# Local attention: who stores the segments, where the residual is summed, and when the merge's pieces are loaded

**Trace summary.** How to read it: one execution, slowest core, us unless ns; L and a number is a source line. 1 busy time by engine, 2 the same in 40 slices (tenths; PEclk the granted TensorE clock), 3 DMA queues, 4 the chain that set the end, 5 groups by cost and what they waited for, 6 DMA issues and landing times. The chain is left out here.

```text
span 2229.3 us, 34778 instructions
## 1 busy us (share of the span) xinstructions
PE 1478.8 (66%) x11466; PEld 1120.4 (50%) x11466; DVE 1344.5 (60%) x3139; ACT 865.0 (39%) x1589; POOL 498.2 (22%) x486
## 2 busy tenths in 40 slices
PE   5998399860788659548874424588739999960162
PEld 2555288750465458425652313477627777750041
DVE  4553587644577557646756776766556666659610
ACT  3553166540466422326655901222235554520020
POOL 0000343203000037430004001677600000000275
PEclk8999599985899859869995565699959999965586
DMA  2000333323322121323210003011130000050054
GB/s 58 22 1 5 70 77 85 76 41 63 86 73 73 54 92 52 72 60 78 73 31 10 1 0 129 21 52 53 49 86 1 0 0 0 1 168 16 15 126 68
DMA packets 167296, 113.53 MB, mean 51 GB/s; under 512 B 20161, under 2 KB 159737, under 8 KB 166244
## 3 DMA queue, kind: packets, MB, share of 16 engines
q1 hardware_dynamic: 148610, 78.03, 13.7%
q0 software_dynamic: 13328, 20.99, 4.3%
q10 hardware_dynamic: 5202, 12.51, 1.8%
HBM read 47.99 MB, written 25.95 MB: 33 GB/s over the span
## 5 line engine op out<-in xcount | busy, mean ns | idle before, releaser
L2442 ACT ACTIVATE bil_pr<-psum,bil_nm 128x256 f32<-128x256 f32 x256 | 107.3, 470 | 133.2 <-DVE bil_nm L2470 133.2
L2470 DVE TENSOR_REDUCE bil_nm<-psum 128x2 f32<-128x512 f32 x128 | 88.2, 689 | 96.7 <-PE psum L2348 96.4
L2789 POOL DMA_INDIRECT ec_xg<-ec_tokens,ec_idx_u x32 | 31.9, 998 | 498.2 <-DVE ec_idx_u L2768 488.7
L2348 PE MATMUL psum<-bil_ut,bil_tq 128*128 128x256 f32 x512 | 135.0, 387 | 0.0
L207 PE MATMUL psum<-tok_feat,tok_w 101*116 101x512 f32 x224 | 105.2, 613 | 21.9 <-DVE tok_feat L330 11.0
L1316 DVE TENSOR_REDUCE l0mha_nm<-psum 128x2 f32<-128x512 f32 x128 | 87.0, 688 | 42.0 <-PE psum L1077 41.5
L1316 DVE TENSOR_REDUCE l1mha_nm<-psum 128x2 f32<-128x512 f32 x128 | 87.0, 688 | 41.8 <-PE psum L1077 41.5
L855 DVE TENSOR_REDUCE win_nm<-psum 120x4 f32<-120x480 f32 x128 | 83.2, 654 | 41.0 <-PE psum L599 40.1
L1548 ACT ACTIVATE l2moe_hid<-l2moe_hp 128x512 f32<-128x512 f32 x72 | 45.3, 630 | 149.2 <-DVE l2moe_hp L1791 149.2
L723 ACT ACTIVATE win_pt<-psum 120x480 f32<-120x480 f32 x128 | 72.9, 570 | 75.1 <-PE psum L611 74.4
L2348 PEld LDWEIGHTS psum<-bil_ut,bil_tq 128*128 128x128 f32 x512 | 93.1, 192 | 17.3 <-issue 7.0
(11 more groups left out here) (658 smaller groups left out, 4070.0 us busy)
## 6 DMA issues: line engine op xcount, KB each, us to landing
win_qs<-win_parts SPq DMA_DIRECT2D x96, 64.0 KB, 2.5
win_ks<-win_parts SPq DMA_DIRECT2D x96, 64.0 KB, 2.6
l0mha_qs<-l0mha_parts SPq DMA_DIRECT2D x96, 64.0 KB, 2.7
l0mha_ks<-l0mha_parts SPq DMA_DIRECT2D x96, 64.0 KB, 2.6
l1mha_qs<-l1mha_parts SPq DMA_DIRECT2D x96, 64.0 KB, 2.7
l1mha_ks<-l1mha_parts SPq DMA_DIRECT2D x96, 64.0 KB, 2.6
l2moe_got<-l2moe_out SPq DMA_DIRECT2D x8, 512.0 KB, 7.2
ec_wd<-in_ec_down SPq DMA_DIRECT2D x16, 256.0 KB
```

The costliest lines, as they stand in the source:

```text
L2348: mm = pe.matmul(PS[:, h % 4, q * L:(q + 1) * L], tq[p][:, h, q * P:(q + 1) * P], ut[p][:, :], start=True, stop=True)
L2442: i = act.activation(pr[h % 4][:, q, :], PS[:, h % 4, q * L:(q + 1) * L], ACT.Exp, bias=nm[:, h, q:q + 1])
L2470: dve.tensor_reduce(nm[:, h, :], PS[:, h % 4, :].rearrange("q (j c) -> q j c", j=2), AX.X, ALU.max, negate=True).then_inc(s["mx"], 1)
```

**Starting point.**

- time, median of 3 runs: 2236.8 us (2229.08 to 2239.6)
- time of the profiled execution: 2231.07 us
- its span: 2229.3 us
- mean granted TensorE clock: 0.824 of full speed
- PE, DVE, ACT, POOL busy, whole span: 1478.8, 1344.5, 865.0, 498.2 us
- PE busy, 300 to 340 us and 340 to 380 us (in the loop): 38.91 and 36.17 of 40 us
- granted clock, the same two stretches: 1.00 and 0.96
- DMA share of the 16 engines, 300 to 460 us: 0.24 to 0.35
- DMA share, 500 to 520 us (in the merge): 0.78

**Computes.**

```python
def _L0_attn_ref(x, ln_g, ln_b, w_in, b_in, w_out, b_out):
    W_WIN, HOP, NHEAD = 20, 10, 8
    B, L, C = x.shape                                  # 16, 256, 128
    starts = np.arange(0, L - W_WIN + 1, HOP)          # 24 windows
    S = starts.shape[0]
    idx = starts[:, None] + np.arange(W_WIN)
    segs = x[:, idx].reshape(B * S, W_WIN, C)
    normed = _layernorm(segs, ln_g, ln_b)
    segs_out = normed + _mha(normed, w_in, b_in, w_out, b_out)
    chunks = segs_out.reshape(S, B, W_WIN, C)
    vals = chunks.transpose(1, 0, 2, 3).reshape(B, S * W_WIN, C)
    flat_idx = idx.reshape(-1)
    out = jnp.zeros_like(x).at[:, flat_idx].add(vals)
    cnt = jnp.zeros((B, L), x.dtype).at[:, flat_idx].add(1.0)
    return out / jnp.clip(cnt, 1.0)[..., None] + x

h = h + _L0_attn_ref(_layernorm(h, axis=-1), ...)
```

**Patch.** Four things. GpSimd issues the four segment stores of each step in place of the SyncE queue. The output bias and the residual, which VectorE added within the loop (`add_bias`) and ahead of the merge's loads (one pass over `t.H`), are added by GpSimd: three quarters of the tiles in the block ahead of the loop, the last quarter first thing in the loop's block. Of the 50 pieces of the merge, the SyncE queue issues 31 in the loop's last steps, into rows of `t.U` that are no longer read and a new buffer, and 6 behind the last store in the same block; the block behind the loop clears only one half-sized buffer and loads the last 13. The merge's statistics are unrolled. To make room, the fp32 masks share memory with a buffer of the loop.

```diff
+        m.first = [t.U[:, 0:NB, :], sb("first1", [P, NB, D])[:, :, :]]
+        m.second0 = t.U[:, NB:2 * NB, :]
...
-            ln_scales(nc, t, "ln_a", clear=(s,))
+            ln_scales(nc, t, "ln_a", clear=(s, m.s))
...
+            def add_residual(pool, k):
+                x = t.H[:, 8 * k:8 * k + 8, :]
+                pool.tensor_tensor(x.rearrange("p (b h) c -> p b h c", h=2), x.rearrange("p (b h) c -> p b h c", h=2),
+                                   bias2[:, :, :].unsqueeze(1).broadcast_to([P, 4, 2, D]), ALU.add)
+                pool.drain()
+                pool.tensor_tensor(x, x, t.U[:, 8 * k:8 * k + 8, :], ALU.add)
+                pool.drain()
...
                 def _(pool):
                     pool.memset(zero[:, :], 0.0)
                     pool.memset(nms[:, :, :], 0.0)
+                    pool.memset(m.first[1], 0.0).then_inc(m.s["first1"], 1)
...
                     pool.nop().then_inc(s["filled"], 1)
+                    pool.wait_ge(s["biased"], 1)
+                    for k in range(3):
+                        pool.wait_ge(s["normed"], k + 1)
+                        add_residual(pool, k)
...
+                        u.then_inc(s["normed"], 1)
                         dve.drain()
+                        if k == 1:
+                            dve.wait_ge(s["weights"], 16 * len(loads))
+                            for h in two:
+                                i = dve.tensor_scalar(bias2[:, h, :], w.bvo[:, 1, :], cover[:, h:h + 1], None, ALU.mult)
+                            i.then_inc(s["biased"], 1)
...
                 @block.gpsimd
                 def _(pool):
                     zeros = zero[:, :].unsqueeze(2).broadcast_to([P, 2, L])
+                    add_residual(pool, 3)
...
+                    def store(b):
+                        pool.wait_ge(s["stored"], b + 1)
+                        for j in four:
+                            base = b * (NW * WIN) + (j % 2) * 2 * WT
+                            rows = SEG[base:base + 2 * WT, :].rearrange("(i o w) c -> o i w c", o=2, w=WIN)[j // 2]
+                            pool.dma_start(rows, sg[b % 2][:, j, :]).then_inc(t.sent[f"sent{b % 2}"], 16)
                     for i in steps:
                         if there(i + 5):
                             cut(i + 5)
+                        if i == NB - 5:
+                            pool.wait_ge(s["u"], NB)
+                            pool.memset(m.second0[0:10], 0.0).then_inc(m.s["second0"], 1)
+                        if there(i - 2):
+                            store(i - 2)
...
-                    def store(b):
-                        sp.wait_ge(s["stored"], b + 1)
...
-                        if there(i - 2):
-                            store(i - 2)
-                    for p in two:
-                        sp.wait_ge(s[f"sent{p}"], 64 * NB // 2)
+                        if i == NB - 4:
+                            all_stored(8)
+                            sp.wait_ge(m.s["second0"], 1)
+                            load_half(sp, SEG, m.first[0], FIRST0, m.s["loaded0"])
+                        if i == NB - 2:
+                            load_half(sp, SEG, m.second0, SECOND0, m.s["loaded0"])
+                        if i == NB - 1:
+                            all_stored(11)
+                            sp.wait_ge(m.s["first1"], 1)
+                            load_half(sp, SEG, m.first[1], FIRST1[:6], m.s["loaded1"])
+                    all_stored(NB - 1)
+                    load_half(sp, SEG, m.first[1], FIRST1[6:], m.s["loaded1"])
...
-                    def add_bias(b):
-                        for h in two:
-                            x = t.H[:, b * 2 + h, :]
-                            dve.scalar_tensor_tensor(x, w.bvo[:, 1, :], cover[:, h:h + 1], x, ALU.mult, ALU.add)
...
-                            if h == 4 and there(i):
-                                add_bias(i)
...
+FIRST0 = [(10 * q, q, 0, 10) for q in range(12)] + [(120, 12, 0, 8)]
+SECOND0 = [(10 + 10 * q, q, 10, 20) for q in range(11)] + [(120, 11, 10, 18)]
+FIRST1 = [(0, 12, 8, 10)] + [(2 + 10 * q, 13 + q, 0, 10) for q in range(11)]
+SECOND1 = [(0, 11, 18, 20)] + [(2 + 10 * q, 12 + q, 10, 20) for q in range(12)]
+
+def load_half(queue, SEG, buf, pieces, sem):
+    seg = SEG.rearrange("(s b w) c -> s w b c", b=NB, w=WIN)
+    for row, q, w0, w1 in pieces:
+        queue.dma_start(buf[row:row + w1 - w0], seg[q, w0:w1]).then_inc(sem, 16)
...
         @block.sync
         def _(sp):
-            sp.dma_start(share[:, :], a["c_share"]).then_inc(s["share"], 16)
             sp.wait_ge(s["cleared"], 1)
-            for piece in pieces:
-                if piece[0] is first:
-                    load(sp, *piece)
-            for h in range(2):
-                sp.wait_ge(s[f"loaded{h}"], arrived[h])
+            load_half(sp, SEG, second1, SECOND1[:7], s["loaded1"])
+            sp.wait_ge(s["loaded1"], arrived[1])
...
         @block.scalar
         def _(act):
-            act.wait_ge(s["emptied"], 1)
-            for piece in pieces:
-                if piece[0] is second:
-                    load(act, *piece)
+            act.wait_ge(s["cleared"], 1)
+            load_half(act, SEG, second1, SECOND1[7:], s["loaded1"])
...
         def _(dve):
-            dve.memset(second[:, :, :, :], 0.0).then_inc(s["emptied"], 1)
-            dve.tensor_tensor(t.H[:, :, :], t.H[:, :, :], t.U[:, :, :], ALU.add)
+            dve.memset(second1[:, :, :], 0.0).then_inc(s["cleared"], 1)
             dve.wait_ge(s["share"], 16)
             for h in range(2):
                 dve.wait_ge(s[f"loaded{h}"], arrived[h])
...
```

More of the change, by code:

```diff
@@ L470, in windowed_attention @@
         t.U = sb("u", [P, NT, D])
+        m = NS()
+        m.first = [t.U[:, 0:NB, :], sb("first1", [P, NB, D])[:, :, :]]
+        m.second0 = t.U[:, NB:2 * NB, :]
+        m.share = sb("share", [P, 2])
+        m.s = Sems(nc, sub, "merge", "share clear second0 first1 cleared loaded0 loaded1")
         SEG = nc.dram_tensor("window_out", [NB * NW * WIN, D], F32).ap()
@@ L474, in lb @@
                 return loop.enter_context(nc.sbuf_tensor(f"win_{name}", shape, dt))
-            s = Sems(nc, loop, "win", "weights masks masks16 rows filled u tr ut qk_ps qk parts copied "
+            s = Sems(nc, loop, "win", "weights masks masks16 normed biased rows filled u tr ut qk_ps qk parts copied "
                                       "stacks0 stacks1 stacks2 stacks3 stacks4 maxed0 maxed1 maxed2 maxed3 maxed4 "
                                       "st_ps mx nms nt_ps mt stt_ps exp v_ps v av_ps sums turned norm ot_ps ot out_ps "
-                                      "stored sent0 sent1")
-            ln_scales(nc, t, "ln_a", clear=(s,))
+                                      "stored")
+            ln_scales(nc, t, "ln_a", clear=(s, m.s))
             w = attention_weights(nc, loop, a, "win")
@@ L484, in windowed_attention @@
             gb, cover = lb("gb", [P, 2]), lb("cover", [P, 2])
-            masks, masks16 = lb("masks", [P, 3, L]), lb("masks16", [P, 3, L], BF16)
+            masks16, bias2 = lb("masks16", [P, 3, L], BF16), lb("bias2", [P, 2, D])
             us, ut = [lb(f"us{i}", [P, 2, D]) for i in two], [lb(f"ut{i}", [P, L]) for i in range(8)]
@@ L496, in windowed_attention @@
             st = lb("st", [P, 2, 4 * WT])
+            masks = st[:, :, :].rearrange("p g q -> p (g q)")[:, 0:3 * L].rearrange("p (n l) -> p n l", n=3)
             rc, oc, ot = lb("rc", [WT, 4, NH]), lb("oc", [WT, 4, NH, HD]), lb("ot", [P, 4, WT])
@@ L541, in _ @@
                         for i in range(8 * k, 8 * k + 8):
-                            dve.tensor_scalar(t.U[:, i, :], t.H[:, i, :], t.MEAN[:, i:i + 1], t.RSTD[:, i:i + 1],
-                                              ALU.subtract, ALU.mult)
+                            u = dve.tensor_scalar(t.U[:, i, :], t.H[:, i, :], t.MEAN[:, i:i + 1], t.RSTD[:, i:i + 1],
+                                                  ALU.subtract, ALU.mult)
+                        u.then_inc(s["normed"], 1)
                         dve.drain()
+                        if k == 1:
[3 more added lines that the diff above has]
+                            i.then_inc(s["biased"], 1)
                         for i in range(8 * k, 8 * k + 8):
@@ L741, in rows_out @@
                         if there(b - 2):
-                            act.wait_ge(s[f"sent{b % 2}"], (b // 2) * 64)
+                            act.wait_ge(t.sent[f"sent{b % 2}"], (b // 2) * 64)
                         act.activation(sg[b % 2][:, :, :].rearrange("q j c -> q (j c)"), PS[0:WT, 5, :],
@@ L802, in give_maxima, with all_stored @@
                                          mt[b % 2][:, 2 * y:2 * y + 2, :]).then_inc(s[f"maxed{b % 5}"], 16)
-                    def store(b):
-                        sp.wait_ge(s["stored"], b + 1)
[L806 to L809, removed]
+                    def all_stored(b):
+                        for p in two:
```

(29 more changed lines are left out.)

**Effect.** The kernel now needs 1.1% less time.

| | before | after |
|---|---|---|
| time, median | 2238.2 us (4 runs, 2229.08 to 2239.77) | 2211.28 us (4 runs, 2209.93 to 2211.99) |
| time of the profiled execution | 2231.07 us | 2211.82 us |
| span | 2229.3 us | 2210.0 us |
| mean granted TensorE clock | 0.824 | 0.824 |
| POOL busy, whole span | 498.2 us | 556.0 us |

The ratio is 0.9891 with a 95% interval of 0.9871 to 0.991: the kernel is 1.1% faster. The profiled executions differ by less than the medians (19.3 against 26.9 us), since the profiled one of before is among the faster of its kernel. So the causes are read from stretches inside the traces.

A forecast was written before the change was run, and what follows sets the result against it. It took the merge as bound by late pieces without overlap, and the loop by the SyncE queue delaying the maxima's DMA; -20 (merge) - 7 (loop) + 8 (ahead of it) = -19 us gave 2218 us, range 2204 to 2232.

The forecast's parts named there:

- -20 for the merge: Merge behind the loop: about 27 us instead of 46.4, with 13 pieces left to load instead of 50.
- -7 for the loop: Loop: the maxima's DMA leaves sooner, so most of TensorE's 8.3 us of waiting for it goes, say 7.
- +8 ahead of the loop: Ahead of the loop: GpSimd's sums end near 245 us, about 7 us later, plus 1 for slowed VectorE.
- half 0 is there at once: Merge: half 0 of the pieces is already loaded when the block behind the loop begins.
- The forecast's 27 us: Merge, from clearing memset to next normalization: stores, loads and block's end, half-sized memset, two VectorE passes; 27 instead of 46.4 us.
- 1.5 us for the last stores: Start of the merge: the last stores, issued from GpSimd, add about 1.5 us.
- 4 us for six loads and the block's end: Start of the merge: six loads and the end of the loop's block add 4 us.
- with the last loads under the first: Merge: the last loads hide under the first of two VectorE passes of about 9.5 us each.
- the 19 us that the forecast gave the passes alone: Merge: two passes of VectorE, of about 9.5 us each.
- 1 more for VectorE slowed by GpSimd at the same memory: Ahead of the loop: VectorE, sharing memory with GpSimd's sums, loses 1 us.
- The last quarter hides behind the first projection: Loop's start: GpSimd's last quarter of sums runs behind the first projection and adds no time.
- The rival that stayed away: Loop: dear GpSimd stores delay its cuts, fourteen steps 2 us longer each, 2253 us; slower by over 0.5%: chance 0.07.

**Why the time fell by 1.1%, and why the prediction's two small terms were off.**

The forecast was 2218 us, 19 us less, from three terms: -20 for the merge, -7 for the loop, +8 ahead of the loop. Measured was 2211.28 us against 2238.2, ratio 0.9891 (0.9871 to 0.991). In the traces the three stretches changed by -22.8, -14.2 and +13.8 us. The direction and the main term held; the other two were too small by 7.2 and 5.8 us and cancelled, so the time came out near the forecast partly by luck.

In short: the kernel is faster because 37 of the merge's 50 pieces are loaded before its block begins, and because the SyncE queue, rid of the stores, no longer makes TensorE wait in the loop. The merge and the loop together gained 37.0 us in the traces, and GpSimd's additions ahead of the loop took 11.9 us of that back.

**The main cause, the merge (forecast -20, measured -22.8).** From the loop's last eviction to the next normalization it took 52.3 us before and 29.5 us after. With all 50 pieces loaded behind the loop again the changed kernel took 2227.77 us, and this stretch 46.0 us. So 16.5 us come from loading 37 pieces before the block begins, and 6.3 us from the rest, of which the shorter clearing and the unrolled statistics are parts. These figures are good to about 3 us: the old merge took 50.3 and 51.0 us in two other kernels, and the new one 32.4 and 32.1 us in two others, so the gain lies between 18 and 23 us. The step "half 0 is there at once" was right: VectorE's first sum began right behind its memset. The forecast's 27 us ran from the first clearing memset of before. Of them, 1.5 us for the last stores and 4 us for six loads and the block's end were too much: the block began 8.5 us after the last eviction did, in place of 5.9 us, so 2.6 us and not 5.5, and four stores took GpSimd 2.43 us, against 3.08 us on the SyncE queue. The step "with the last loads under the first" pass failed: VectorE waited 3.07 us for them. Two passes and this wait came to 19.2 us, the 19 us that the forecast gave the passes alone.

**The loop (forecast -7, measured -14.2).** The forecast took the SyncE queue, which issued without a pause, as what made TensorE wait 8.3 us for the DMA of the maxima, and counted just those waits. The mechanism was right: with only the stores moved to GpSimd the kernel took 2221.2 us against 2233.91, and the loop 223.2 us against 236.6; with only the bias addition left out of the loop it took 235.0, and TensorE still waited 6.9 us. The term was half the true size because the long waits also cost clock. The three longest steps of before, 15.8, 15.7 and 14.3 us among others of 11.6, hold waits of 2.45, 2.38 and 1.65 us and show a granted clock of 0.89, 0.89 and 0.88; in the first of them it fell from 1.00 to 0.50 (2.4 to 1.2 GHz) behind the wait and stayed there for three microseconds. The three waits of 0.4 to 0.7 us left it at 1.00. Over ten steps before (312.2 to 441.9 us, 129.7 us long) TensorE was busy 118.1 us, and over the like ten after (115.4 us long) 112.4 us: 8.6 us less idle, 5.7 us less at work. The Trainium skill, in "TensorE: Matmul & The Clock Gate", section "HAM oscillation — how this bites in real kernels", describes a matmul loop in which TensorE loses its clock at every wait for a DMA. The trace agrees for the three long waits, and not for the three short ones.

**Ahead of the loop (forecast +8, measured +13.8).** The forecast had GpSimd's sums end the block, near 245 us, and allowed 1 us for VectorE. GpSimd did end at 246.5 us, but VectorE ended later, at 249.9 in place of 237.8 us: its two groups of eight normalizing operations took 8.91 and 4.67 us beside the sums, in place of 2.12 each, 9.3 us of the 12.1. Each operation that started beside an addition of GpSimd ended 0.08 us after it. With GpSimd's sums left out they took 2.12 us and the whole kernel 2200.31 us; with three quarters of the sums held back until VectorE was done they took 2.12 us too. So the failing step is "1 more for VectorE slowed by GpSimd at the same memory". The Trainium skill, in "SBUF — State Buffer", section "SBUF: two separate sides", has VectorE and GpSimd share one pair of ports that is an exclusive lock and not a split of bandwidth; the trace agrees, with VectorE operations of 0.33 us held for up to 2.36 us, until GpSimd's addition was over. "The last quarter hides behind the first projection" failed too: from the second normalization's start to the first cut it took 10.4 us in place of 8.7 us, with six normalizing operations at 5.72 us. Moving the sums gained little by itself: with the bias left out of the loop, the loop took 1.6 us less (235.0 against 236.6 us), and the residual's pass on VectorE, 4.4 us, lay under the merge's loading. The residual has to be added early because the overlapped pieces land in the rows that hold it; whether the bias could have stayed in the loop no run tested.

**The rival that stayed away.** The forecast's way to a slower kernel was that stores from GpSimd would be dear and hold up its cuts, 2 us a step. Each took 0.62 us, in steps that last 11.6 us of which GpSimd was busy 6.8.

What stays open is why the last pieces of the merge land 2.6 to 2.9 us later in two of the experiments than in the changed kernel, with the same transfers.

**What to carry to other kernels.**

Ask of a DMA queue what it issues per step and not only what it moves: a queue without a pause in its timeline can be the bottleneck, though no busy row shows it, and moving the transfers that nobody waits for to an idle engine's queue can bring a whole stretch back to TensorE's own pace. Price a long wait of TensorE in a full loop at more than its length: compare the busy time of a step that waited with one that didn't, for the slower clock. Before work is given to GpSimd ahead of the critical path, look at what VectorE does beside it; an idle engine isn't free if its long instructions hold up short ones on the critical path, and here some 11 us of the gain went that way.

**What the runs showed of the hardware that was not expected.**

- Beside GpSimd's additions over two SBUF inputs, eight normalizing operations of VectorE (128x128, fp32, one tensor input) took 8.91 us against 2.12 us: those that started beside an addition ended 0.08 us after it, one of 0.33 us got through in between, and so on. Meanwhile the same engine's eight statistics took 1.64 us with GpSimd at work and without, and GpSimd's own addition went only from 2.34 to 2.40 us.
- GpSimd's memsets hold it up too: the first eight took 3.97 us before and 5.34 us after, where one more memset of 1.81 us was put beside them. In both, the first two ended 0.08 to 0.15 us after a memset of GpSimd did, having taken 2.2 to 3.2 us.
- A wait of 2.45 us in TensorE's stream was followed by three microseconds at a granted clock of 0.50; it cost 1.7 us of extra work beside the wait itself. Waits of 2.38 and 1.65 us cost as much; those of 0.39 to 0.72 us left the clock at 1.00. In the kernel without the bias in its loop a wait of 2.54 us cost 2.8 us of extra work.
- A store of 120 rows of 512 bytes took 0.62 us of GpSimd and, by four in 3.08 us, 0.77 us of the SyncE queue, and landed 2.7 us (median) after its issue from GpSimd.
